# Two buffers instead of one for the stacked keys of an attention

## Chip, core and metric

One core of a Trainium2 chip runs the whole kernel. The metric is the device time of one execution in microseconds. Its median over three runs of the kernel before is 3004.58 us (3000.83 to 3006.28).

## What is computed

A decoder of two layers over 32 sequences of 128 tokens, width 128, 16 heads of 8. Each layer is a self attention, a cross attention over a context of the same size, and a mixture of 8 experts. The two attentions that matter here are the cross attention of layer 0, with a mask, and the self attention of layer 1, with the causal mask alone:

```python
att = jnp.einsum('bhqd,bhkd->bhqk', qp, kp) * (1.0 / jnp.sqrt(jnp.float32(hd)))
m = causal[None, None, :, :] & mask[:, None, :, :]      # layer 1: causal alone
att = jnp.where(m, att, jnp.float32(-1000000000.0))
att = jax.nn.softmax(att, axis=-1)
y = jnp.einsum('bhqk,bhkd->bhqd', att, vp)
y = y.transpose(0, 2, 1, 3).reshape(Bn, Tq, Cn)
return y @ Wo + bo
```

The decoder adds the attention's input to this and normalises each token over its 128 values.

## The kernel before

Six stages run one after the other. Four of them are attentions, and `attention()` builds three: the self attention of layer 0 (with its top 32), and the two above, for which `in_parts` is true. Only these two have the tile `k_st`. In the trace the tiles of the first are named `L_xattn_...` between 880 and 1225 us, and those of the second `L_attn_...` between 1560 and 1905 us. The other two kinds of stage are the pivot attention and the experts.

Within such a stage each engine runs its own program over slots `t`, one batch (sequence) to a slot, and works in one slot on several batches at different steps. A slot has four quads q = 0 to 3, each for four heads.

- ScalarE at q = 1 takes the projected queries and keys of batch t+2 out of the bank, twice: at full width (`qk`) and rounded (`split[:, 0]`), L826 and L828. GpSimd subtracts the two (L537), so that `split` holds a high and a low part of each, and signals `lo_ready`.
- SyncE stores `split` to memory (L448, `parts_stored`), and one slot later fetches it in another order: six transfers, three into `k_st` (L438) and three into `q_st` (L439), each of 32 partitions. They stack high and low parts of the keys and the queries over 96 partitions, so that one product gives the three partial products.
- GpSimd spreads `k_st` over four heads at a time with a mask into `k_bd` (L545, four instructions of 96x512 per batch). The first waits for the six transfers (`stacked`), and all four signal `kbd_ready`. `k_bd` and `q_st` have two halves, for even and odd batches; `k_st` has one.
- TensorE scores a quad (L640), adds the mask with a second product (L646, or L648 for the causal one), transposes the weights of an earlier quad (L665) and weighs the values (L674). At the end of a slot it transposes the outputs (L682) and the next inputs (L591, L593), at q = 1 it projects (L599 to L604) and applies the output weights (L717).
- VectorE finds the maxima (L1108), copies the transposed weights (L1115), and does the normalising and the statistics (L946 to L975: `o_n`, `x_sum`, `stats`, `x_new`). In the stage with a mask it makes `m_add` at a slot's start (L1085).

All order comes from semaphores and from each engine's program order. SyncE's order in slot t is: the loads of batch t+3 (they wait for the transposes of batch t+1 and, with a mask, for its `m_add`), the six fetches of batch t+1, the store of the output of batch t-3, `x_res` of batch t, the store of the parts of batch t+2. In slot 2 of the layer 1 stage it also issues the loads of the experts' weights ahead of the fetches. GpSimd's order in slot t is: `x_bo` of batch t-2 (L524), `split` of batch t+2, `k_bd` 0 and 1 of batch t+1, `var_eps` and `rstd` of batch t-2 (L566, L568), `k_bd` 2 and 3 of batch t+1. PE's scorings in slot t are those of batch t, and its transposes and projections those of batch t+2.

The three waits ahead of the six fetches are L433 to L435: for the parts in memory, for the scorings of two batches before (they read the same half of `q_st`), and for the four `k_bd` of the batch before (they read the one `k_st`).

Of the kernel before, what the change touches and what calls it, by code (L numbers as in the profile page):

```python
# [21 lines left out]
P = 128  # L22
H = 16
HD = 8
NQ = 4
QH = 4
# [38 lines left out]
def wait(eng, sem, batch, each, more):  # L65

    if batch.reg is None and batch.off < 0:
        return
    eng.wait_ge(sem, batch.count(each, more))
# [15 lines left out]
def bcast(ap, axis, n):  # L85

    return ap.unsqueeze(axis).to_broadcast([*ap.shape[:axis], n, *ap.shape[axis:]])
# [97 lines left out]
def attention(nc, name, c, x, kv, out, wq, bq, wk, bk, wv, bv, wo, bo, *,  # L185
# [24 lines left out]
    STACK = 3 * 32  # L210
# [5 lines left out]
    with ExitStack() as ctx:  # L216
        def sb(nm, shape, dt=F32):
            return ctx.enter_context(nc.sbuf_tensor(f"{name}_{nm}", shape, dt))
# [20 lines left out]
        if in_parts:  # L239
            qk = sb("qk", [P, 2, P])  # L240
            split = sb("split", [P, 2, 2, P], F32R)
            q_st = sb("q_st", [STACK, 2, NQ, P], F32R)
            k_st = sb("k_st", [STACK, NQ, P])
            k_bd = sb("k_bd", [STACK, 2, H, P], F32R)
        else:
            q_t = sb("q_t", [P, 2, P])
            k_t = sb("k_t", [P, P])
            k_bd = sb("k_bd", [P, 2, H, P])
# [110 lines left out]
        kbd_ready = sem("kbd_ready")  # L359
# [7 lines left out]
        if in_parts:  # L367
            parts_stored = sem("parts_stored")
            stacked = [sem("stacked0"), sem("stacked1")]
# [19 lines left out]
        with nc.Block() as block:  # L389
            @block.sync  # L390
            def _(sp):
                if rel_bias is not None:
                    sp.dma_start(table[:], rel_bias).then_inc(table_in, 16)

                def load_weights():
                    for n, w in enumerate((wq, wk, wv, wo)):
                        sp.dma_start(w_raw[:, n, :], w).then_inc(weights_in, 16)
                    for n, b in enumerate((bq, bk, bv)):
                        sp.dma_start(bcol[:, n:n + 1], b.rearrange("(p a) -> p a", a=1)).then_inc(weights_in, 16)
                    if gates is not None:  # L400
                        sp.dma_start(bcol[:, 3:4], bcast(gates, 1, HD).unsqueeze(2)).then_inc(weights_in, 16)
                    if add_on_pe:
                        sp.wait_ge(set_pool, 1)
                        sp.dma_start(bo_pad[0:1, :], bo.rearrange("(a n) -> a n", a=1)).then_inc(weights_in, 16)
                    else:
                        sp.dma_start(bo_pad[:], bo.rearrange("(a n) -> a n", a=1).to_broadcast([P, P])).then_inc(weights_in, 16)

                def load_bias():
                    sp.wait_ge(rows_ready, 3)
                    sp.dma_start(bias_rows, rows_sb[:]).then_inc(rows_out, 16)  # L410
                    sp.wait_ge(rows_out, 16)

                    rows = bass.AP(bias_rows.tensor, 0, [[1, P], [bias_rows.shape[1], H], [1, P]])
                    sp.dma_start(bias_sb[:], rows).then_inc(bias_in, 16)

                def slot_in_parts(t):

                    load, stack, split_in, done = t.plus(3), t.plus(1), t.plus(2), t.plus(-3)
                    if load.within(NB):
                        wait(sp, tr_done, t.plus(1), 1, 1)  # L420
                        if mask is not None:
                            wait(sp, m_ready, t.plus(1), 1, 1)
                        sp.dma_start(x_tok[:, load.par, :], x[load.index]).then_inc(tok_in[load.par], 16)
                        if kv is not None:
                            sp.dma_start(kv_tok[:, load.par, :], kv[load.index]).then_inc(tok_in[load.par], 16)
                        if mask is not None:
                            sp.dma_start(m_raw[:, load.par, :], mask[load.index]).then_inc(tok_in[load.par], 16)
                    if t.off == -3:
                        load_weights()
                    if later is not None and t.off == 2:  # L430
                        later.load(sp)
                    if stack.within(NB):
                        wait(sp, parts_stored, stack, 16, 16)  # L433
                        wait(sp, s_done, stack.plus(-2), NQ, NQ)
                        wait(sp, kbd_ready, stack.plus(-1), NQ, NQ)  # L435
                        rows = parts_out[stack.index].rearrange("(j r) n t -> n r j t", j=NQ)
                        for a, (qn, kn) in enumerate(((0, 1), (2, 1), (0, 3))):
                            sp.dma_start(k_st[32 * a:32 * a + 32], rows[kn]).then_inc(stacked[stack.par], 16)  # L438
                            sp.dma_start(q_st[32 * a:32 * a + 32, stack.par].bitcast(F32), rows[qn]).then_inc(stacked[stack.par], 16)  # L439
                    if done.within(NB):  # L440
                        wait(sp, x_ready, done, 1, 1)
                        sp.dma_start(out[done.index], x_new[:, done.par, :]).then_inc(stored[done.par], 16)
                    if t.within(NB):
                        wait(sp, x_bo_ready, t.plus(-2), 1, 1)
                        sp.dma_start(x_res[:, t.par, :], x[t.index]).then_inc(res_in[t.par], 16)
                    if split_in.within(NB):
                        wait(sp, lo_ready, split_in, 1, 1)
                        sp.dma_start(parts_out[split_in.index], split[:].rearrange("p a n t -> p (a n) t").bitcast(F32))\  # L448
                            .then_inc(parts_stored, 16)

                def slot(t):

                    if in_parts:
                        slot_in_parts(t)
                        return
                    if t.reg is None and t.off == -1:
                        load_weights()
                    if t.reg is None and t.off == 0 and rel_bias is not None:
                        load_bias()
                    if later is not None and t.reg is None and t.off == 2:  # L460
                        later.load(sp)
                    load = t.plus(2)
                    if load.within(NB):
                        wait(sp, tr_done, t, 1, 1)
                        if mask is not None:
                            wait(sp, m_ready, t, 1, 1)
                        sp.dma_start(x_tok[:, t.par, :], x[load.index]).then_inc(tok_in[t.par], 16)
                        if kv is not None:
                            sp.dma_start(kv_tok[:, t.par, :], kv[load.index]).then_inc(tok_in[t.par], 16)
                        if mask is not None:  # L470
                            sp.dma_start(m_raw[:, t.par, :], mask[load.index]).then_inc(tok_in[t.par], 16)
                    if t.within(NB):

                        wait(sp, y_done if add_on_pe else x_bo_ready, t.plus(-2), 1, 1)
                        sp.dma_start(x_res[:, t.par, :], x[t.index]).then_inc(res_in[t.par], 16)
                    done = t.plus(-2)
                    if done.within(NB):
                        wait(sp, x_ready, done, 1, 1)
                        sp.dma_start(out[done.index], x_new[:, t.par, :]).then_inc(stored[t.par], 16)

                slots(sp, slot, NB, EARLY)
                for par in range(2):
                    sp.wait_ge(stored[par], 16 * (NB // 2))

            @block.gpsimd
            def _(pool):
# [29 lines left out]
                def slot(t):  # L516
                    for q in range(NQ):
                        if not halved:
                            keep_top(t, q)
                        b = t.plus(-2)  # L520
# [13 lines left out]
                        b = t.plus(2)  # L534
# [4 lines left out]
                        b = t.plus(1)  # L539
                        if in_parts and q >= 2 and b.within(NB):  # L540
                            for j in (0, 1) if q == 2 else (2, 3):
                                if j == 0:
                                    wait_par(pool, stacked, b, 6 * 16)
                                wait(pool, s_done, b.plus(-2), NQ, j + 1)
                                pool.tensor_tensor(k_bd[:, b.par, QH * j:QH * j + QH, :],  # L545
                                                   bcast(k_st[:, j, :], 1, QH),
                                                   bcast(c.quadmask[0:STACK], 2, P), ALU.mult).then_inc(kbd_ready, 1)
                        if not in_parts and q >= 2 and b.within(NB):

# [1784 lines left out]
```

## Time and profile before

| | us |
|---|---|
| median of three runs | 3004.58 |
| the profiled execution | 3001.25 |
| its span, first to last instruction | 2999.5 |

| engine | busy us | share of the span |
|---|---|---|
| VectorE (DVE) | 2462.5 | 82% |
| TensorE (PE) | 2194.7 | 73% |
| GpSimd (POOL) | 2034.0 | 68% |
| ScalarE (ACT) | 1740.8 | 58% |

The page of the profile is read from the shares down to the lines: the busy shares are means over all six stages, so for two of them one has to look into their own stretch of time. A row of the waits says which engine stood idle in front of which line, and what ended it. A row of the timeline gives the start and the duration of an instruction, or of several of one line in a row, and in brackets the idle time ahead of it with its releaser. The granted clock of TensorE is a mean over a stretch as a share of 2.4 GHz; its two levels are 1.2 and 2.4 GHz. The mean over the span is 0.865.

### The profile page before, as it was taken

What the parts mean: (1) busy time and instruction counts of PE and PEld (TensorE: products, weight loads), DVE (VectorE), ACT (ScalarE), POOL (GpSimd) and SP (SyncE); (2) the same over time, 40 slices, a digit from 0 to 9 for tenths busy, and PEclk for the clock granted to TensorE, in tenths of its full rate; (3) what the DMA queues carried; (4) which work ended last, traced back from release to release, by engine and by line L of the source; (5) the groups of instructions that cost most, each with busy time, mean ns of one, the idle gap of its engine ahead of it and who ended that gap; (6) DMA issues with size and microseconds to landing.
All of it is one profiled execution on the core that took longest, in us unless ns stands there. A gap on an engine that the chain in (4) does not pass through costs nothing. (4 is left out here: it accounts for less than half of the span.)

```text
span 2999.5 us, 75132 instructions
## 1 busy us (share of the span) xinstructions
PE 2194.7 (73%) x24633; PEld 1411.5 (47%) x24633; DVE 2462.5 (82%) x10974; ACT 1740.8 (58%) x5608; POOL 2034.0 (68%) x2516
## 2 busy tenths in 40 slices
PE   5676666766647888699986888666676667654998
PEld 2333333333325555477764555344454444433776
DVE  7999999999965877767764777499999999996676
ACT  3444444444436767355545776488888888862454
POOL 5776777777745656455554666399999998965455
PEclk8778778777778999699997999798989998975999
DMA  2000000000003333100003333101111111101000
GB/s 67 9 7 9 9 8 9 7 9 9 7 13 92 102 100 97 40 4 8 8 13 105 93 92 90 35 13 20 23 21 21 21 20 20 20 14 38 4 11 15
DMA packets 223372, 97.68 MB, mean 33 GB/s; under 512 B 89618, under 2 KB 210084, under 8 KB 222884
## 3 DMA queue, kind: packets, MB, share of 16 engines
q1 hardware_dynamic: 222884, 92.06, 11.2%
q8 instruction: 199, 3.26, 0.5%
q14 instruction: 289, 2.37, 0.3%
HBM read 60.51 MB, written 31.47 MB: 31 GB/s over the span
## 5 line engine op out<-in xcount | busy, mean ns | idle before, releaser
L509 POOL TENSOR_SCALAR L_attn_keep<-L_attn_s,L_attn_top 128x128 f32<-128x128 f32 x512 | 300.0, 605 | 227.5 <-DVE L_attn_top L926 227.5
L2131 POOL TENSOR_TENSOR L_ffn_hid_lo<-L_ffn_hid,L_ffn_hid_hi 128x512 fp32r<-128x512 f32 x216 | 279.2, 1293 | 237.1 <-ACT L_ffn_hid_hi L2208 236.9
L1346 POOL TENSOR_SCALAR L_xattn_keep<-L_xattn_s,L_xattn_cut 128x128 f32<-128x128 f32 x512 | 348.0, 697 | 70.3 <-DVEq L1665 70.0
L665 PE MATMUL bank<-ident,L_attn_p 128*128 128x128 f32 x1024 | 184.4, 310 | 209.3 <-POOL L_attn_p L513 209.2
L926 DVE MAX8 L_attn_top<-L_attn_work 128x8 f32<-128x128 f32 x1536 | 331.1, 276 | 0.0
L665 PEld LDWEIGHTS bank<-ident,L_attn_p 128*128 128x128 f32 x1024 | 136.9, 158 | 355.2 <-POOL L_attn_p L513 344.0
L935 DVE MATCH_REPLACE8 L_attn_work<-L_attn_top,L_attn_work 128x128 f32<-128x128 f32 x1024 | 270.3, 274 | 0.0
L2268 DVE TENSOR_TENSOR L_ffn_prod<-L_ffn_silu,bank 128x512 f32<-128x512 f32 x216 | 148.1, 686 | 145.6 <-PE bank L2146 133.1
L2218 ACT ACTIVATE L_ffn_silu<-bank 128x512 f32<-128x512 f32 x216 | 129.1, 598 | 231.6 <-PE bank L2146 229.9
L819 ACT ACTIVATE L_attn_s<-bank 128x512 f32<-128x512 f32 x128 | 76.5, 597 | 267.7 <-PE bank L650 267.6
L545 POOL TENSOR_TENSOR L_attn_k_bd<-L_attn_k_st,quadmask 96x512 fp32r<-96x512 f32 x128 | 130.3, 1038 | 105.0 <-DMA L_attn_q_st<-L_attn_parts 105.0
L802 ACT ACTIVATE L_attn_p<-bank,L_attn_neg_max 128x128 f32<-128x128 f32 x512 | 147.7, 381 | 91.7 <-DVE L_attn_neg_max L1108 88.1
L1435 PE MATMUL bank<-L_xattn_k_bd,L_xattn_q 128*128 128x512 f32 x256 | 152.9, 682 | 62.2 <-POOL L_xattn_k_bd L1363 40.6
L545 POOL TENSOR_TENSOR L_xattn_k_bd<-L_xattn_k_st,quadmask 96x512 fp32r<-96x512 f32 x128 | 131.0, 1044 | 99.5 <-DMA L_xattn_q_st<-L_xattn_parts 99.5
L644 PE MATMUL bank<-L_attn_k_bd,L_attn_q_t 128*128 128x512 f32 x256 | 196.7, 862 | 0.5 <-POOL L_attn_k_bd L560 0.5
L802 ACT ACTIVATE L_xattn_p<-bank,L_xattn_neg_max 128x128 f32<-128x128 f32 x512 | 147.6, 380 | 82.9 <-DVE L_xattn_neg_max L1108 78.6
L650 PE MATMUL bank<-L_attn_bias_sb,flip 128*128 128x512 f32 x256 | 179.9, 794 | 0.0
L802 ACT ACTIVATE L_attn_p<-L_attn_s,L_attn_neg_max 128x128 f32<-128x128 f32 x512 | 162.4, 391 | 26.3 <-DVE L_attn_neg_max L939 26.2
L513 POOL TENSOR_TENSOR L_attn_p<-L_attn_p,L_attn_keep 128x512 f32<-128x512 f32 x128 | 162.4, 1269 | 19.9 <-POOL L_attn_keep L509 19.9
L1451 PE MATMUL bank<-ident,L_xattn_p 128*128 128x128 f32 x512 | 95.8, 316 | 107.5 <-POOL L_xattn_p L1353 105.2
L1525 ACT ACTIVATE L_xattn_p<-L_xattn_s,L_xattn_neg_max 128x128 f32<-128x128 f32 x512 | 172.8, 478 | 0.0
L1353 POOL TENSOR_TENSOR L_xattn_p<-L_xattn_p,L_xattn_keep 128x512 f32<-128x512 f32 x128 | 162.7, 1271 | 14.6 <-POOL L_xattn_keep L1346 0.6
(325 smaller groups left out, 7527.1 us busy)
## 6 DMA issues: line engine op xcount, KB each, us to landing
L_xattn_parts<-L_xattn_split SPq DMA_DIRECT2D x32, 256.0 KB, 2.2
L_attn_parts<-L_attn_split SPq DMA_DIRECT2D x32, 256.0 KB, 2.3
L_xattn_k_st<-L_xattn_parts SPq DMA_DIRECT2D x96, 64.0 KB, 2.0
L_xattn_q_st<-L_xattn_parts SPq DMA_DIRECT2D x96, 64.0 KB, 2.0
L_attn_k_st<-L_attn_parts SPq DMA_DIRECT2D x96, 64.0 KB, 2.0
L_attn_q_st<-L_attn_parts SPq DMA_DIRECT2D x96, 64.0 KB, 2.0
x_after<-L_attn_x_new SPq DMA_DIRECT2D x64, 64.0 KB, 1.6
L_xattn_x_tok<-x_after SPq DMA_DIRECT2D x64, 64.0 KB, 2.1
```

Of the source, the lines that this page charges most:

```text
L509: op = pool.tensor_scalar(keep[:, h, :], s_sb[:, j, h, :], least, None, ALU.is_ge)
L545: pool.tensor_tensor(k_bd[:, b.par, QH * j:QH * j + QH, :], bcast(k_st[:, j, :], 1, QH), bcast(c.quadmask[0:STACK], 2, P), ALU.mult).then_ ...
L644: mm = pe.matmul(dst, lhs, k_bd[:, b.par, QH * j:QH * j + QH, :], start=True, stop=not added)
L650: mm = pe.matmul(dst, c.flip[:], bias_sb[:, QH * j:QH * j + QH, :], start=False, stop=True)
L665: mm = pe.transpose(PT[j % 2][:, P * h:P * h + P], p_sb[:, j, h, :], c.ident[:])
L802: op = act.activation(p_sb[:, j, h, :], src, ACT.Exp, bias=neg_max[:, j, h:h + 1])
L926: op = dve.max(top8[:, j, h, r, :], src[:, j, h, :])
L935: op = dve.match_replace(out=work[:, j, h, :], in_to_replace=top8[:, j, h, r, :], in_values=(work if r else s_sb)[:, j, h, :], imm_value=T ...
L1346: op = pool.tensor_scalar(keep[:, h, :], s_sb[:, b.par, j, h, :], cut[:, j, h:h + 1], None, ALU.is_ge)
L1353: pool.tensor_tensor(p_sb[:, j, :, :], p_sb[:, j, :, :], keep[:], ALU.mult).then_inc(p_ready, 1)
L1525: op = act.activation(p_sb[:, j, h, :], s_sb[:, b.par, j, h, :], ACT.Exp, bias=neg_max[:, j, h:h + 1])
L2131: pool.tensor_tensor(hid_lo[:, n % 2, :], hid[:, n % 2, :], hid_hi[:, n % 2, :].bitcast(F32), ALU.subtract).then_inc(hid_lo_ready, 1)
```

## The change

`k_st` gets a second half, and the transfers write, and the `k_bd` instructions read, the half of the batch's parity. SyncE's wait for `kbd_ready` goes from the batch before to two batches before. Nothing else is changed; the stages without `in_parts` don't have this code.

```diff
-            k_st = sb("k_st", [STACK, NQ, P])
+            k_st = sb("k_st", [STACK, 2, NQ, P])
...
                         wait(sp, parts_stored, stack, 16, 16)
                         wait(sp, s_done, stack.plus(-2), NQ, NQ)
-                        wait(sp, kbd_ready, stack.plus(-1), NQ, NQ)
+                        wait(sp, kbd_ready, stack.plus(-2), NQ, NQ)
                         rows = parts_out[stack.index].rearrange("(j r) n t -> n r j t", j=NQ)
                         for a, (qn, kn) in enumerate(((0, 1), (2, 1), (0, 3))):
-                            sp.dma_start(k_st[32 * a:32 * a + 32], rows[kn]).then_inc(stacked[stack.par], 16)
+                            sp.dma_start(k_st[32 * a:32 * a + 32, stack.par], rows[kn]).then_inc(stacked[stack.par], 16)
...
                                 pool.tensor_tensor(k_bd[:, b.par, QH * j:QH * j + QH, :],
-                                                   bcast(k_st[:, j, :], 1, QH),
+                                                   bcast(k_st[:, b.par, j, :], 1, QH),
                                                    bcast(c.quadmask[0:STACK], 2, P), ALU.mult).then_inc(kbd_ready, 1)
```

## Rows read from the trace of the kernel before

**Rows 1.** By tile, the scoring of both stages: count, ns min/median/max, first and last start.
```profile
L640 PE MATMUL bank<-L_xattn_k_bd,L_xattn_q_st x128: 467/482/796, 914.9 to 1212.5; 96*128 96x512 f32 x128
...
L640 PE MATMUL bank<-L_attn_k_bd,L_attn_q_st x128: 473/495/796, 1593.7 to 1894.3; 96*128 96x512 f32 x128
...
L_attn_parts<-L_attn_split SPq DMA_DIRECT2D x32, 256.0 KB, 2.3
```

**Rows 2.** The waits of TensorE and of SyncE: us in total, times, longest.
```profile
PE bank L640 <- POOL L_attn_k_bd L545: 32.8, 26, 5.5
PE bank L640 <- POOL L_xattn_k_bd L545: 26.2, 23, 3.1
...
SPq L69 <- POOL L_attn_k_bd L545: 139.9, 31, 7.7
SPq L69 <- POOL L_xattn_k_bd L545: 89.6, 31, 5.1
...
SPq L69 <- DVE L_xattn_m_add L1085: 23.1, 16, 3.0
```

**Rows 3.** Timeline, one lap in the layer 1 stage: start, duration, engine, line.
```profile
1703.67 0.32 SPq L438 DMA_DIRECT2D L_attn_k_st<-L_attn_parts  x1
...
1703.96 0.72 POOL L537 TENSOR_TENSOR L_attn_split<-L_attn_qk,L_attn_split 128x256 fp32r<-128x256 f32 x1
...
1705.92 0.43 SPq L439 DMA_DIRECT2D L_attn_q_st<-L_attn_parts  x1
...
1706.35 0.18 DVE L963 BATCH_NORM_AGGREGATE L_attn_mv<-L_attn_stats 128x2 f32<-128x6 f32 x1
...
1707.35 0.43 SPq L448 DMA_DIRECT2D L_attn_parts<-L_attn_split  x1
...
1707.96 2.04 POOL L545 TENSOR_TENSOR L_attn_k_bd<-L_attn_k_st,quadmask 96x512 fp32r<-96x512 f32 x2 [3.28 <-DMA L_attn_q_st<-L_attn_parts]
...
1709.05 0.50 PE L640 MATMUL bank<-L_attn_k_bd,L_attn_q_st 96*128 96x512 f32 x1 [0.93 <-POOL L_attn_k_bd L545]
...
1710.74 2.04 POOL L545 TENSOR_TENSOR L_attn_k_bd<-L_attn_k_st,quadmask 96x512 fp32r<-96x512 f32 x2
...
1712.86 0.32 SPq L438 DMA_DIRECT2D L_attn_k_st<-L_attn_parts  x1
```

**Rows 4.** Timeline, scorings at a slot's ends: layer 1 stage, then two of layer 0.
```profile
1714.38 0.50 PE L640 MATMUL bank<-L_attn_k_bd,L_attn_q_st 96*128 96x512 f32 x1
...
1681.14 0.51 PE L640 MATMUL bank<-L_attn_k_bd,L_attn_q_st 96*128 96x512 f32 x1 [1.06 <-POOL L_attn_k_bd L545]
...
1688.00 0.49 PE L640 MATMUL bank<-L_attn_k_bd,L_attn_q_st 96*128 96x512 f32 x1
...
1690.69 0.48 PE L640 MATMUL bank<-L_attn_k_bd,L_attn_q_st 96*128 96x512 f32 x1
...
1032.64 0.49 PE L640 MATMUL bank<-L_xattn_k_bd,L_xattn_q_st 96*128 96x512 f32 x1
...
1035.44 0.48 PE L640 MATMUL bank<-L_xattn_k_bd,L_xattn_q_st 96*128 96x512 f32 x1
```

**Rows 5.** Stretches of low clock, with PEclk third from last; sums: layer 0, layer 1.
```profile
1681.20:1684.60 3.40, 3.40 (x20) 2.45 (x21) 1.83 (x3) 1.49 (x5) 3.32 (x5) 0.57 0.07 17
...
1619.80:1630.00 10.20, 5.76 (x27) 3.98 (x27) 2.84 (x4) 2.63 (x9) 5.28 (x8) 0.52 0.24 65
...
sum 34.00, PE 30.47 PEld 20.01 DVE 16.92 ACT 13.38 POOL 30.23; mean PE 3.81 PEld 2.50 DVE 2.11 ACT 1.67 POOL 3.78
...
sum 30.60, PE 25.44 PEld 17.09 DVE 14.21 ACT 11.91 POOL 24.65; mean PE 3.63 PEld 2.44 DVE 2.03 ACT 1.70 POOL 3.52
```

**Rows 6.** By tile, two VectorE lines of the layer 0 stage: ns min/median/max.
```profile
L1085 DVE SCALAR_TENSOR_TENSOR L_xattn_m_add<-L_xattn_m_raw,causal x32: 278/282/1045, 895.5 to 1195.6; 128x128 bf16<-128x128 uint8 x32
...
L975 DVE TENSOR_SCALAR L_xattn_x_new<-L_xattn_x_sum,L_xattn_mv,L_xattn_rstd x32: 335/837/1181, 942.3 to 1223.5; 128x128 f32<-128x128 f32 x32
```

**Rows 7.** Timeline of GpSimd behind the loads of the experts' weights.
```profile
1623.15 2.03 POOL L545 TENSOR_TENSOR L_attn_k_bd<-L_attn_k_st,quadmask 96x512 fp32r<-96x512 f32 x2 [7.91 <-DMA L_attn_q_st<-L_attn_parts]
```

## Prediction

> **What bounds the kernel now.** The change touches two of the six stages: the cross attention of layer 0 and the self attention of layer 1. I read first where each begins and ends, by the scoring matmuls: 914.9 to 1212.5 us (297.6) and 1593.7 to 1894.3 us (300.6) [rows 1]. Each is 31 laps of one batch and the three further quads of the last batch, 5.33 us (next paragraph), so a lap is (297.6 - 5.33) / 31 = 9.43 us in the first and 9.52 us in the second. I call a lap of the loop over batches a slot.
>
> Next I read who waits. TensorE waits 26.2 and 32.8 us for `k_bd`, and SyncE waits 89.6 and 139.9 us for the same `k_bd` in its wait at L435 (the profile puts it under the helper's L69), before it fetches the stacks [rows 2]. Both facts belong to one ring, which the timeline of the second stage shows link by link [rows 3]: the last `k_bd` of a batch ends, SyncE issues the six fetches of the next batch from 1703.67 to 1705.92 (2.25 us to the last start), that lands and GpSimd starts at 1707.96 (2.04), two `k_bd` run (2.04), variance and rstd follow until 1710.74 (0.74), two more `k_bd` run until 1712.78 (2.04), and at 1712.86 the next fetch starts (0.08). Sum 9.19, and 1703.67 to 1712.86 is 9.19. The ring has no slack in it: fetch and use of the single `k_st` alternate. It is the bound of an ordinary slot here, not an engine's work.
>
> What would bound without it is TensorE's own order. Its four scorings of a slot start at 1709.05 and 1714.38 for the first and last, 5.33 us apart [rows 3, 4]. From the last scoring to the next batch's first takes 2.69 us where `k_bd` had long been there (1688.00 to 1690.69), and 2.80 in the first stage with its second transpose (1032.64 to 1035.44) [rows 4]. That gives free slots of 5.33 + 2.69 = 8.02 and 5.33 + 2.80 = 8.13 us.
>
> **Two further costs sit in the 9.43 and 9.52.** One is TensorE's clock. From 1681.20 the granted clock is 0.57 over 3.4 us, that is the 1.2 GHz level for nearly all of it; it fell right after a scoring that had waited 1.06 us for `k_bd` [rows 4, 5]. In that slot the last scoring comes 1688.00 - 1681.14 = 6.86 us after the first instead of 5.33: a fall costs 1.53. The stretches at the low level add up to 34.0 us in the first stage and 30.6 in the second [rows 5], ten and nine times 3.4. The other is the load of the experts' weights in the second stage, which delays one fetch: GpSimd idles 7.91 us there [rows 7] where an ordinary slot has 3.28 [rows 3], so 4.6 are lost, and TensorE then runs 10.2 us at a clock of 0.52 [rows 5], worth up to 3 x 1.53 = 4.6.
>
> **The change part by part.**
> - *The wait in front of the fetches* goes back from `k_bd` of the batch before to that of two before. That one is a whole slot old, so it never holds. What is late next on SyncE: `parts_stored` of the same batch. The store is issued at 1707.35 in its slot [rows 3] and takes some 2.3 us to land [rows 1]; it is then at 1709.65, and the fetch now starts at 1712.86. So even with the store where it is the fetch could come 3.2 us earlier. The store itself waits behind six fetches and two other issues on SyncE and can move up to the end of the split, 1704.69 [rows 3].
> - *The wait for `s_done`* of two batches before is met: those scorings lie a full slot back.
> - *The order on GpSimd* is unchanged: x_bo, split, two `k_bd`, rstd, two `k_bd`. With the first scoring of the slot at 0 (1699.86 for the slot drawn in [rows 3], which is 9.19 before 1709.05), the split ends at 4.83. The early fetch in a slot of 8.02: the store goes out at 4.83, lands at 7.1, which is -0.9 of the next slot; five issues later and 2.04 on, at 3.5, it has landed. So the first `k_bd` no longer waits for data but for the split, starts at 4.85 and ends at 5.9. The scoring wants it at 8.02. Slack 2.1 us, for the third and fourth `k_bd` more. Variance and rstd come only behind the statistics, which end at 1706.53, that is 6.7 [rows 3]; two `k_bd` after the split end at 6.9 anyway, rstd at 7.7, and the last pair near 9.7, 1.7 into the next slot, before the split there. GpSimd idles 3.28 of its 9.19 us [rows 3], so its work is 5.9 per slot: no bound.
> - *Queued behind the fetches on SyncE*: the store of the output, the load of `x_res`, the next parts. They move up with the fetches. The ring that replaces the old one, parts, landing, six fetches, two issues, parts, is 2.3 + 8 x 0.475 = 6.1 us, under 8.02.
> - *The address of `k_st`*, even or odd half: same shapes, same counts, so 0 us for 128 `k_bd` and 96 fetches per stage. More on-chip memory, no instruction. Below nothing it cannot be.
>
> **The sum.** First stage: 31 x (9.43 - 8.13) = 40.3 us. Second: 31 x (9.52 - 8.02) = 46.5, less the weights' delay that stays, 4.6 + 4.6 = 9.2: 37.3. This takes all other falls of the clock as gone, since the fall shown began where TensorE had waited for `k_bd`, and that wait goes. Together 77.6. I take off 3 us because GpSimd and VectorE hold each other up at new places (0.1 per slot of the first stage), 3 for fetches that land late and now and then reach through the slack, and 2 for a clock fall that stays. That leaves 69.6. The profiled execution has a span of 2999.5 and took 3001.25, so 2931.7; it lies 3.3 under the median of the three runs, 3004.58, and from that I get 2935.
>
> **The mask's rule on SyncE, weighed.** In the first stage the loads of a slot wait for `m_add` of the next batch, and the fetches are queued behind them. SyncE waits 23.1 us for it already now, 16 times [rows 2]. `m_add` takes 0.28 at its median and up to 1.045, `x_new` 0.335 at its least and 0.837 at its median [rows 6]: the long ones have a `k_bd` on GpSimd beside them. With `k_bd` moved earlier this can hit `m_add` in each slot. The ring is then m_add, three loads and five fetches issued (8 x 0.475 = 3.8), landing 2.04, two `k_bd` 2.08, hold released 0.2: 8.12 us, level with the 8.13 of TensorE. The Trainium skill, page "SBUF — State Buffer", section "Who interferes with whom", says of this that a VectorE instruction with two inputs in on-chip memory, or in a two-port mode, and a GpSimd instruction exclude each other for the whole instruction. By that rule the hold could be up to a `k_bd` for `m_add` and for `x_new` each; the trace agrees in size with 1.045 against 0.28.
>
> **The rivals.**
> 1. *The clock keeps falling.* The falls might come of what TensorE does at each slot's end, with the wait or without it. Then only the waits go: 26.2 + 32.8 = 59.0, less 4.6 for the weights and 3 each for holds and late fetches: 48.4, giving 2956. For it: falls are far rarer than waits, so a wait alone doesn't make one. Against: the fall shown follows a wait.
> 2. *The mask gates the first stage.* If `m_add` and `x_new` are held by 0.76 and 0.84 - 0.335 = 0.50 and half of that reaches the ring or TensorE, a slot is 8.13 + 0.63 = 8.76, the first stage gains 20.8 instead of 40.3, less the same deductions: 2955. For it: the ring is level with TensorE. Against: the median of `m_add` is 0.28, so most are not held now.
> 3. *Nothing is freed.* If `parts_stored` arrives with the old `k_bd`, the fetch stays. It was worked out above as 3.2 us earlier, so this needs a store that takes over 5 us. 3004.
> 4. *Slower: the clock falls in every slot.* A denser order moves TensorE's pauses against the stretches in which the clock is set. One fall per slot adds 1.53: slots of 9.66 and 9.55, so 31 x (9.66 - 9.43) + 31 x (9.55 - 9.52) + 9.2 of the weights = 17.3 us slower, 3022. It decides above 1.3 us of loss per slot, nearly one fall in each; now there are 19 stretches in 62 slots. Against it: less idle, not more.
>
> **How the numbers follow.** Forecast 0.62, rival 1 0.14, rival 2 0.14, rival 3 0.05, rival 4 0.03; 0.02 for a loss of another kind. A time within 0.2% (6 us) is about what this measurement can't tell from no change. Faster 0.91, same 0.05, slower 0.04. Low end: the full 77.6 and a weights' delay that shrinks by 5 us, 2922. High end: rivals 1 and 2 with some 8 us more of late fetches each, 2964; that leaves out rivals 3 and 4 and some of the edges.
>
> **What would show each step.** Right: in the profile after, SyncE's wait for `k_bd` at L435 is gone, its fetches start 3 us or more ahead of the end of the last `k_bd` of the batch before, TensorE's wait for `k_bd` falls from 26.2 and 32.8 to under 8 each, slots read 8.0 and 8.1 to 8.3 us, the low-clock stretches shrink from 34.0 and 30.6 to under 15 in all beside the weights. Rival 1 shows as slots of 8.0 with many 9.5 between; rival 2 as a first stage whose slot is 8.6 or more with long `m_add` and SyncE waiting for it; rival 3 as unchanged fetch times. Wrong would be a wait I did not price: `stored`, `x_ready` on SyncE ahead of the parts, or fetches that land in 3 us instead of 2.

## The result, and the profile after

The changed kernel takes 2920.31 us (median of 4 runs, 2917.78 to 2923.34), against 3003.45 for the kernel before (median of 4, 3000.83 to 3006.28). The ratio is 0.972, 95% interval 0.9704 to 0.9736: 83.1 us less. The forecast was 2935, range 2922 to 2964; the change brings 13.5 us more than the 69.6 worked out, and the time lies 1.7 us under the range; 1.1 of these 1.7 are the median of the kernel before, 3004.58 when the forecast was made and 3003.45 with its fourth run. The profiled execution took 2923.34 us with a span of 2921.6.

The scorings of both stages by tile, then the waits on them and of SyncE, of the changed kernel (they answer to [rows 1] and [rows 2]):

```profile
L640 PE MATMUL bank<-L_xattn_k_bd,L_xattn_q_st x128: 467/482/793, 912.9 to 1171.3; 96*128 96x512 f32 x128
...
L640 PE MATMUL bank<-L_attn_k_bd,L_attn_q_st x128: 472/481/797, 1552.9 to 1809.4; 96*128 96x512 f32 x128
```

```profile
PE bank L640 <- POOL L_attn_k_bd L545: 6.9, 2, 3.5
...
PE bank L640 <- POOL L_xattn_k_bd L545: 4.4, 5, 3.0
...
SPq L69 <- DVE L_xattn_m_add L1085: 61.7, 28, 3.8
SPq L448 <- POOL L_attn_split L537: 47.7, 30, 8.6
SPq L442 <- DVE L_attn_x_new L975: 35.8, 25, 6.4
SPq L438 <- DMA L_attn_parts<-L_attn_split: 26.1, 30, 3.7
```

The layer 0 stage spans 258.4 us instead of 297.6, the layer 1 stage 256.5 instead of 300.6: 39.2 + 44.1 = 83.3, the whole gain as these two profiles have it (among profiles of an unchanged stage the span differs by 3 to 4 us, see the last section). SyncE's wait for `k_bd` (89.6 and 139.9 us) is gone from the list. In its place SyncE waits for the mask's `m_add`, for the split, for `x_new` ahead of the store of the output, and for the parts in memory. The wait for `x_new` was there 4 times and 16.7 us in all before; the prediction named it as one that it had not priced.

The timeline of an ordinary slot of the layer 1 stage after (it answers to [rows 3]):

```profile
1689.56 0.47 PE L640 MATMUL bank<-L_attn_k_bd,L_attn_q_st 96*128 96x512 f32 x1
1689.68 0.73 POOL L537 TENSOR_TENSOR L_attn_split<-L_attn_qk,L_attn_split 128x256 fp32r<-128x256 f32 x1 [2.02 <-ACT L_attn_split L828]
...
1690.37 2.03 POOL L545 TENSOR_TENSOR L_attn_k_bd<-L_attn_k_st,quadmask 96x512 fp32r<-96x512 f32 x2
1690.43 0.32 SPq L448 DMA_DIRECT2D L_attn_parts<-L_attn_split  x1
...
1692.49 0.32 SPq L438 DMA_DIRECT2D L_attn_k_st<-L_attn_parts  x1
...
1693.20 2.04 POOL L545 TENSOR_TENSOR L_attn_k_bd<-L_attn_k_st,quadmask 96x512 fp32r<-96x512 f32 x2
...
1693.68 0.48 PE L640 MATMUL bank<-L_attn_k_bd,L_attn_q_st 96*128 96x512 f32 x1
...
1697.56 0.48 PE L640 MATMUL bank<-L_attn_k_bd,L_attn_q_st 96*128 96x512 f32 x1
1697.67 0.73 POOL L537 TENSOR_TENSOR L_attn_split<-L_attn_qk,L_attn_split 128x256 fp32r<-128x256 f32 x1 [2.02 <-ACT L_attn_split L828]
```

The fetch starts 2.75 us ahead of the end of the last `k_bd` (1692.49 against 1695.24), where it used to follow it. The first `k_bd` comes straight behind the split and has no idle time in its row; GpSimd's idle time, 3.28 us for the fetch before, is now 2.02 for ScalarE. The scoring of 1693.68 is the first of its slot and waits for nothing. The scoring of 1697.56 is the same quad as that of 1689.56, one slot later: a slot is 8.00 us. The fetch of 1692.49 comes 2.06 us behind the store of the parts (1690.43), and the store comes right behind the split (1689.68 + 0.73).

The length of each slot in us, from its first scoring to that of the next slot, worked out from the timeline's first scorings of all 32 batches:

```
layer 0 before: 8.4 8.6 8.4 9.8 10.2 9.7 9.0 9.6 9.7 9.0 9.3 9.2 9.7 9.0 10.0 9.3 9.7 9.2 9.3 10.4 10.9 9.4 9.2 9.7 9.0 9.3 9.5 9.7 9.0 10.2 9.8
layer 0 after:  8.4 8.3 8.1 8.1 8.1 8.1 8.5 8.1 8.1 8.1 8.1 8.6 8.1 8.1 8.1 8.1 8.3 8.1 8.1 8.1 8.1 8.7 8.1 8.5 8.1 8.1 9.0 8.1 8.1 7.9 7.2
layer 1 before: 8.4 8.4 13.7 10.9 8.6 9.3 9.3 9.6 9.3 9.6 9.2 9.2 9.2 9.2 9.2 9.5 9.6 9.1 9.2 10.0 9.6 9.2 9.3 9.3 10.3 9.2 9.3 9.3 9.4 10.2 9.2
layer 1 after:  7.0 7.7 11.8 10.3 8.0 8.0 8.0 8.0 8.0 (8.00 up to slot 28) 7.9 7.2
```

The clock over the two stages (PEclk, third from last), before and after:

```profile
914.90:1212.50 297.60, 255.09 (x2195) 167.03 (x2195) 227.88 (x458) 212.00 (x743) 183.30 (x245) 0.93 0.33 96
1593.70:1894.30 300.60, 251.85 (x2165) 163.25 (x2165) 214.94 (x428) 206.05 (x743) 182.13 (x245) 0.93 0.32 95
```

```profile
912.90:1171.30 258.40, 237.68 (x2194) 158.09 (x2194) 233.98 (x458) 209.80 (x743) 183.61 (x245) 0.98 0.37 111
1552.90:1809.40 256.50, 232.97 (x2165) 155.11 (x2165) 202.34 (x428) 204.28 (x743) 182.60 (x245) 0.98 0.38 111
```

And two VectorE lines of the layer 0 stage (they answer to [rows 6]), with `x_new` of the layer 1 stage between them:

```profile
L1085 DVE SCALAR_TENSOR_TENSOR L_xattn_m_add<-L_xattn_m_raw,causal x32: 281/842/1145, 893.5 to 1159.3; 128x128 bf16<-128x128 uint8 x32
...
L975 DVE TENSOR_SCALAR L_attn_x_new<-L_attn_x_sum,L_attn_mv,L_attn_rstd x32: 337/340/1062, 1582.1 to 1820.2; 128x128 f32<-128x128 f32 x32
...
L975 DVE TENSOR_SCALAR L_xattn_x_new<-L_xattn_x_sum,L_xattn_mv,L_xattn_rstd x32: 339/884/1161, 939.6 to 1182.0; 128x128 f32<-128x128 f32 x32
```

`m_add` at its median went from 0.282 to 0.842: it is now held in most slots, as rival 2 had it. Yet the slots read 8.1. The six slots of 8.35 to 9.01 in the middle of the layer 0 stage each hold an issue on SyncE of 1.3 to 1.8 us where 0.43 is the median: five of the six are a fetch, one is a load.

### The profile page after: what moved, and what is told of

Its sections match the earlier page's. It is cut to its first block and busy times, and to the rows that moved or that the text cites. A ratio compares the mean times of both kernels' runs of the same rounds, so it can differ in the third digit from the quotient of the medians.

```text
span 2921.6 us, 75130 instructions
## 1 busy us (share of the span) xinstructions
PE 2178.6 (75%) x24633; PEld 1413.8 (48%) x24633; DVE 2456.8 (84%) x10974; ACT 1735.8 (59%) x5608; POOL 2031.5 (70%) x2516
## 5 line engine op out<-in xcount | busy, mean ns | idle before, releaser
L926 DVE MAX8 L_attn_top<-L_attn_work 128x8 f32<-128x128 f32 x1536 | 340.7, 302 | 0.0
L935 DVE MATCH_REPLACE8 L_attn_work<-L_attn_top,L_attn_work 128x128 f32<-128x128 f32 x1024 | 276.6, 300 | 0.0
L545 POOL TENSOR_TENSOR L_xattn_k_bd<-L_xattn_k_st,quadmask 96x512 fp32r<-96x512 f32 x128 | 130.7, 1042 | 51.8 <-DMA L_xattn_q_st<-L_xattn_parts 51.8
L1451 PE MATMUL bank<-ident,L_xattn_p 128*128 128x128 f32 x512 | 100.8, 329 | 83.3 <-POOL L_xattn_p L1353 81.3
L1535 ACT ACTIVATE L_xattn_v_side<-bank,L_xattn_side 128x128 f32<-128x128 f32 x512 | 148.3, 397 | 19.1 <-DVE L_xattn_side L1619 19.1
```

The source lines that it names most:

```text
L926: op = dve.max(top8[:, j, h, r, :], src[:, j, h, :])
L935: op = dve.match_replace(out=work[:, j, h, :], in_to_replace=top8[:, j, h, r, :], in_values=(work if r else s_sb)[:, j, h, :], imm_value=T ...
```

## The experiments

**Each stage alone, and the halves without the new wait.** From the changed kernel, SyncE's wait is:

```diff
-                        wait(sp, kbd_ready, stack.plus(-2), NQ, NQ)
+                        wait(sp, kbd_ready, stack.plus(-2 if mask is not None else -1), NQ, NQ)   # layer 0 alone
+                        wait(sp, kbd_ready, stack.plus(-1 if mask is not None else -2), NQ, NQ)   # layer 1 alone
+                        wait(sp, kbd_ready, stack.plus(-1), NQ, NQ)                               # halves, old wait
```

> The change for the layer 0 stage alone; in the layer 1 stage SyncE waits for k_bd of the batch before, as before. My theory is that the two stages gain independently: the layer 0 stage's scorings span 258 us instead of 297.6 and its low-clock stretches vanish, the layer 1 stage stays at 300.6 with about 30 us of low clock. Total 3003.5 - 39 = 2964. Rival, that the gain sits mostly in the layer 1 stage or in an interplay of the two: 2975 or more.

> The change for the layer 1 stage alone. Theory: the layer 0 stage stays at 297.6 with 34 us of low clock, the layer 1 stage goes from 300.6 to 256.5, total 3003.5 - 44 = 2959. If the two gains add up, this and the run with layer 0 alone together save the 83 us of the whole change, to within 5.

> The two halves of k_st, but SyncE's wait as before, for k_bd of the batch before. Theory: the addresses cost and bring nothing, 3003 within 0.2%, both stages at 9.4 to 9.5 us per slot. Rival: the fetch into a half that nobody reads is itself quicker, or spaces the accesses better, which would give 5 us or more.

Layer 0 alone: 2965.55 us, ratio to before 0.9869 (0.985 to 0.9887). Layer 1 alone: 2962.94, ratio 0.986 (0.9841 to 0.9879). The kernel before, beside them on the chip, had 3005.63. The savings, 40.1 and 42.7, sum to 82.8, against 83.1 for the whole: they add up, and the rival of an interplay is out. The stage that has the change spans 258.3 and 257.3 us, the other keeps 299.3 and 296.3; layer 0 alone first, then layer 1 alone:

```profile
L640 PE MATMUL bank<-L_xattn_k_bd,L_xattn_q_st x128: 472/481/793, 913.2 to 1171.5; 96*128 96x512 f32 x128
...
L640 PE MATMUL bank<-L_attn_k_bd,L_attn_q_st x128: 472/488/796, 1553.4 to 1852.7; 96*128 96x512 f32 x128
```

```profile
L640 PE MATMUL bank<-L_xattn_k_bd,L_xattn_q_st x128: 472/482/796, 913.1 to 1209.4; 96*128 96x512 f32 x128
...
L640 PE MATMUL bank<-L_attn_k_bd,L_attn_q_st x128: 472/481/793, 1588.4 to 1845.7; 96*128 96x512 f32 x128
```

The halves with the old wait: 3007.01, ratio 1.0001 (0.9991 to 1.0011), and SyncE's waits are back:

```profile
SPq L69 <- POOL L_attn_k_bd L545: 138.8, 31, 7.0
SPq L69 <- POOL L_xattn_k_bd L545: 96.6, 31, 5.1
```

So the other half of the tile costs and brings nothing by itself that could be measured; the gain is the wait.

**TensorE's wait filled with work, in the kernel before.**

```diff
+                    if in_parts and j == 0:
+                        wait(pe, exp_done, b.plus(-1), NQ, NQ - 1)
+                        for _ in range(4):
+                            pe.matmul(S[0][:], c.identbig[:], bcast(c.causal[:], 1, QH), start=True, stop=True)
                     wait(pe, kbd_ready, b, NQ, j + 1)
```

> The kernel before, with four extra matmuls of 128x512 (bf16, into the bank that the scoring overwrites) ahead of TensorE's wait for the first k_bd of each slot; they add work that the output does not need and leave the ring k_bd, fetch, k_bd as it is. Theory A, that TensorE's idle wait is what lets its clock fall: the low-clock stretches of the two stages (34.0 and 30.6 us) shrink to under 10 each while the slots stay at the ring's 9.2, so 292 and 296 us for the stages, 2990 in all. Theory B, that what TensorE does at each slot's end lowers the clock whether it waits or not: 30 us or more stay in each stage and the time is 3003 or more.

2998.53 us, ratio 0.998 (0.997 to 0.999). The two stages by stretch:

```profile
914.80:1209.50 294.70, 268.52 (x2319) 169.13 (x2319) 223.10 (x458) 209.99 (x744) 181.69 (x245) 0.99 0.33 97
1591.70:1889.30 297.60, 265.31 (x2290) 165.75 (x2290) 216.17 (x428) 204.22 (x744) 181.70 (x245) 0.99 0.33 96
```

Theory A holds for the clock: with the wait filled, and nothing else done about it, the clock is 0.99 instead of 0.93, and beside the first few us of each stage, which are at 1.2 GHz in every profile here, no stretch at the low level is left. Rival 1 is out. But the stages span 294.7 and 297.6, and not 292 and 296: the slots keep a median of 9.25 and 9.23 and a mean of 9.35 and 9.45. That is 2.9 and 3.0 less than in the profile before, and no more than profiles differ by themselves: the layer 0 stage with its old wait spans 294.6 to 297.6 us in the four profiles that have it unfilled. One of these, the run with the halves and the old wait, has a mean clock of 0.96 there instead of 0.93 and still spans 297.1. In the whole time the filling brings 7.1 us (3005.63 against 2998.53). In the kernel before a fall of the clock was mostly hidden by the ring, since TensorE had some 1 us of waiting to lose first. What the mean has over the ring's 9.2 are slots of 10 us, there without any fall of the clock. Of the eight slots over 9.9 us in this run, one has the weights, and each of the other seven holds an issue on SyncE of 1.3 to 2.0 us instead of 0.43: six fetches and one store of the parts. Loads of 1.7 to 2.3 us, which come ahead of the ring's wait, made no slot longer than 9.41. From its timeline, with the scorings of the slot of 10.36:

```profile
1686.10 0.50 PE L644 MATMUL bank<-L_attn_k_bd,L_attn_q_st 96*128 96x512 f32 x1 [0.37 <-POOL L_attn_k_bd L545]
...
1690.28 1.51 SPq L439 DMA_DIRECT2D L_attn_q_st<-L_attn_parts  x1
...
1696.46 0.50 PE L644 MATMUL bank<-L_attn_k_bd,L_attn_q_st 96*128 96x512 f32 x1 [1.22 <-POOL L_attn_k_bd L545]
```

The issue's 1.08 us too many come out as 10.36 - 9.2 = 1.16 in the slot.

**Three more fetches per batch, in both kernels.** In the loop over `a` there is a third transfer into a tile of its own, and GpSimd waits for nine instead of six:

```diff
+                            sp.dma_start(spare[32 * a:32 * a + 32, stack.par], rows[kn]).then_inc(stacked[stack.par], 16)
                             sp.dma_start(k_st[...
...
-                                    wait_par(pool, stacked, b, 6 * 16)
+                                    wait_par(pool, stacked, b, 9 * 16)
```

> The kernel before with three more fetches of 64 KB per batch ahead of the others, into a spare tile, extra work that the output does not need. SyncE's issue of them is 3 x 0.475 = 1.43 us in the ring. Theory: the ring has no slack, so each slot of both stages grows by the whole 1.43, to 10.6 at the median; the stages span 342 and 345 us, 3092 in all. Rival, that TensorE or another engine paces the slots of the kernel before: growth under half of that.

> The changed kernel with the same three more fetches per batch. Theory: the layer 1 stage has the slack for them (the ring over the parts would be 6.1 + 1.43 = 7.5, under 8.0), so its slots stay at 8.00. The layer 0 stage has none, since there the ring over the mask was put at 8.12: with 1.43 more its slots go to 9.5. If the ring over the mask is shorter than that, its slots stay at 8.1 or land between. Total about 2920 + 31 x 1.4 = 2963.

The kernel before, with them: 3102.61 us (2 runs, ratio 1.0315, 1.0273 to 1.0357). The changed kernel, with them: 2944.80 (2 runs, ratio to the kernel before without them 0.9791, 0.9754 to 0.9828). By tile, first the one and then the other:

```profile
L642 PE MATMUL bank<-L_xattn_k_bd,L_xattn_q_st x128: 472/502/796, 916.3 to 1262.7; 96*128 96x512 f32 x128
...
L642 PE MATMUL bank<-L_attn_k_bd,L_attn_q_st x128: 472/502/796, 1646.9 to 1991.7; 96*128 96x512 f32 x128
```

```profile
L642 PE MATMUL bank<-L_xattn_k_bd,L_xattn_q_st x128: 472/482/793, 915.8 to 1189.2; 96*128 96x512 f32 x128
...
L642 PE MATMUL bank<-L_attn_k_bd,L_attn_q_st x128: 465/481/796, 1569.5 to 1830.8; 96*128 96x512 f32 x128
```

In the kernel before the stages go to 346.4 and 344.8 us, median slots 10.77 and 10.73: 1.4 and 1.5 more than 9.37 and 9.26, all of the 1.43 added (three issues of 0.475, the usual distance from one start to the next). The ring has no slack: shown. In the changed kernel the layer 1 slots stay at 8.01 at the median: the cover is there. The layer 0 slots go to 8.65 at the median, not 9.5 as I expected, and scatter from 8.12 to 9.64. This expectation missed. The timeline of the changed kernel, without the three more, shows how the ring over the mask runs there:

```profile
1067.16 2.03 POOL L545 TENSOR_TENSOR L_xattn_k_bd<-L_xattn_k_st,quadmask 96x512 fp32r<-96x512 f32 x2 [1.98 <-DMA L_xattn_q_st<-L_xattn_parts]
1068.19 1.15 DVE L1085 SCALAR_TENSOR_TENSOR L_xattn_m_add<-L_xattn_m_raw,causal 128x128 bf16<-128x128 uint8 x1
...
1075.16 2.04 POOL L545 TENSOR_TENSOR L_xattn_k_bd<-L_xattn_k_st,quadmask 96x512 fp32r<-96x512 f32 x2 [1.46 <-DMA L_xattn_q_st<-L_xattn_parts]
1076.33 1.02 DVE L1085 SCALAR_TENSOR_TENSOR L_xattn_m_add<-L_xattn_m_raw,causal 128x128 bf16<-128x128 uint8 x1
```

`m_add` starts while the second `k_bd` of the pair runs and ends with it, 2.18 us after the pair's start (1069.34 - 1067.16). From there to the next pair are 5.82 us of issues and landing. The lap is 2.18 + 5.82 = 8.00, as 1075.16 - 1067.16, and lies just under TensorE's 8.11. `m_add` itself starts 7.73 to 7.77 us after the slot's first scoring, wherever the pair stands. With three more fetches the pair comes later against it. Where `m_add` then meets the second `k_bd`, a lap reads 9.4 and more (9.43 from 1070.70), as expected; where it meets the first, it ends 1.19 after the pair's start and a lap can be as short as 8.4 (8.40 from 958.07); and in other slots it ends before the pair and is not held (0.28). The 8.65 is the middle of this mixture, and not the length of one ring.

**Fetches ahead of the loads.** In `slot_in_parts` the block `if load.within(NB)`, with its waits and its one to three loads, goes behind the block `if stack.within(NB)`.

> The changed kernel with SyncE's six fetches put ahead of the loads of x, the context and the mask in each slot, so that they no longer stand behind the wait for the mask's m_add. Theory: the ring over the mask is a bound only where an issue on SyncE takes 1.2 us or more, 7 of the 31 slots of the layer 0 stage (8.34 to 9.01 against 8.11). Its slots then all read 8.1, the stage spans 256 instead of 258.4, the total falls by 2 to 3. In the layer 1 stage, without a mask, nothing of the slots changes; the weights' loads come behind the fetch of batch 3 only if moved, and they are not. Rival, that the uneven slots come of late landings for whatever order: 258 stays.

> The fetches ahead of the loads, and again three more fetches per batch. With the fetches behind the mask these made the layer 0 slots 8.65 at the median. If that was the ring over the mask, the slots now come back to 8.1 and the stage to 258 or less; if it was the length of SyncE's or the transfers' own work, they stay at 8.6.

With it alone 2914.18 us, ratio 0.9699 (0.9682 to 0.9715); the changed kernel beside it had 2921.27. The layer 0 stage spans 253.9 and its ordinary slots read 8.09 to 8.12 but for one of 8.30, where the changed kernel had six between 8.35 and 9.01, and beside it on this chip seven between 8.21 and 8.98:

```profile
L640 PE MATMUL bank<-L_xattn_k_bd,L_xattn_q_st x128: 466/481/775, 913.5 to 1167.4; 96*128 96x512 f32 x128
```

Fetches whose issue takes 1.3 to 2.2 us are still in this stage (1.72 at 977.71, 2.18 at 1099.02), but their slots are no longer late: with the wait for the mask behind them they have slack. The two first slots are shorter too, 14.8 us together against 15.9 in the changed kernel beside it; in the first profile of the changed kernel they had 16.7, so they differ between executions, and I don't claim them for the order. Of the 7.1 us, 3.6 are in the layer 0 stage and 1.0 in layer 1; the rest lies in later stages whose code is the same, and is not claimed for the order. With the three more fetches, though, 2961.84 (2 runs, ratio 0.9855, 0.9836 to 0.9875), where the old order had 2944.80 on another chip, and the layer 0 slots go to 8.87 at the median. I had expected 8.1 or 8.6, so this missed too. What TensorE waits for then is no longer `k_bd`:

```profile
PE bank L593 <- DMA L_xattn_m_raw<-in_mask_BxSxS_bf_dram: 22.5, 18, 6.8
...
PE bank L642 <- POOL L_xattn_k_bd L547: 1.3, 1, 1.3
```

The loads now stand inside the ring over the parts, instead of under the parts' landing: 2.2 to land, and 9 fetches, 3 loads and 2 more issues at 0.475 make 8.85. With six fetches the same sum is 7.43, under 8.1, so there the order pays. The sum meets the median, but it is an account and was not tried by itself. The run can't tell whether the mask had made the 8.65, as the new order has a ring of its own.

**The experts' weights at another place.**

```diff
-                    if later is not None and t.off == 2:
+                    if later is not None and t.off == NB - 1:
```

> The kernel before, with the loads of the layer 1 experts' weights moved from slot 2 to slot 31 of the layer 1 attention, where SyncE has nothing left to fetch. It measures the weights' delay, which the prediction put at 9.2 us in both kernels. Theory now, from the kernel before's own slots 2 and 3 (13.74 and 10.85 against 9.2): about 6 us of it can be had, so the stage spans 294 instead of 300.6. The prediction's figure would give 291.5.

> The changed kernel with the weights' loads moved in the same way. Its slots 2 and 3 read 11.76 and 10.32 against 8.00, so the delay is 6.1 us, not the 9.2 of the prediction: the stage spans 250 to 251 instead of 256.5, the total falls by 6. The prediction's figure would give 247.

Before: 3003.48, ratio 0.9985 (0.9972 to 0.9998), the layer 1 stage 296.9 us. After: 2915.52, ratio 0.9697 (0.9668 to 0.9725), the stage 250.5:

```profile
L640 PE MATMUL bank<-L_attn_k_bd,L_attn_q_st x128: 472/481/793, 1553.5 to 1804.0; 96*128 96x512 f32 x128
```

In the changed kernel the weights' delay is 6.0 us (256.5 - 250.5), or 5.2 from the last two runs below (255.6 - 250.4), and not 9.2. For the kernel before the two profiles give 300.6 - 296.9 = 3.7, and its 294 was missed; but with the weights in slot 2 and the old wait that stage spans 296.8 and 299.3 in other runs here, so the 3.7 can't be told from the scatter. How the delay arises in the changed kernel, at the place of the weights:

```profile
1579.39 0.80 PE L640 MATMUL bank<-L_attn_k_bd,L_attn_q_st 96*128 96x512 f32 x1 [3.52 <-POOL L_attn_k_bd L545]
```

```profile
1577.60:1584.40 6.80, 5.01 (x23) 3.33 (x24) 2.36 (x3) 2.08 (x8) 5.15 (x7) 0.50 0.25 72
```

TensorE waits 3.52 us for `k_bd`, and its clock is at the low level for 6.8 us, the first 1.8 of them inside that wait. The two slots are 3.8 and 2.3 us longer than 8.00.

**The change again, and the two additions together.** The last run is the changed kernel with the fetches ahead of the loads and the weights in slot 31.

> The changed kernel once more, beside the others of this group on one chip. 2920 within 5, both attention stages at 258.4 and 256.5 us; what differs lies in the other stages.

> Both: the weights' loads in slot 31 and the fetches ahead of the loads. The two touch different stages and should add: layer 0 stage 256, layer 1 stage 250.5, 2912 in all, 5 to 9 under the changed kernel.

The change again: 2921.27, ratio 0.9717 (0.9701 to 0.9733), stages 257.5 and 255.6. Both additions: 2907.90, ratio 0.9678 (0.9662 to 0.9694), stages 253.9 and 250.4, the best time here: 13.4 under the change beside it on the same chip, where 5 to 9 were expected. The stages account for 8.8 of that (3.6 and 5.2); the rest lies in the other stages, whose code is the same.

## Why the prediction was right or wrong

- *The ring is the bound, and the changed wait frees it: right.* The old wait brings all of it back, and 1.43 us more in the ring gives 1.4 to 1.5 more per slot.
- *The free slots of 8.02 and 8.13: right.* They read 8.00 in every slot of layer 1 from the fifth to the last but two, and 8.10 to 8.14 in 21 of the 31 of layer 0. The clock no longer falls in them: beside the first 4 to 10 us of each stage and the 6.8 at the weights, no stretch at the low level is left.
- *GpSimd starts behind the split, slack for the third and fourth `k_bd`: right* in layer 1. In layer 0 it still idles for the fetch, 51.8 us over 29 slots, without harm to TensorE. The fetch starts 2.75 us ahead of the end of the last `k_bd`, not "3 us or more": it waits for the parts in memory, and these for the split. The wait for `x_new` that was not priced came 25 times in layer 1, and the slots are 8.00 all the same.
- *The step that failed is the sum's last one, the terms for the weights and the deductions.* The forecast saving was 69.6, the measured one 83.1. In layer 1 the sum was 31 x 8.02 + 5.33 + 9.2 = 263.2, and 256.5 is the span, 6.7 less. Of these, 3.2 are "the weights' delay that stays, 4.6 + 4.6 = 9.2": slots 2 and 3 were 3.8 and 2.3 longer than the others. The slot with the pause lost 3.8 us and not 4.6, and the next one, at the low clock, 2.3 and not 4.6: the low level lasted 6.8 us instead of 10.2, and began inside the pause, where it costs nothing. The first two slots were 1.4 shorter than full ones, the last two 0.9, the last quads 0.7, and the 25 others 0.5 together: I had taken the ends of a stage for full slots. In layer 0 the sum was 31 x 8.13 + 5.33 = 257.4, and 258.4 is the span. Here the six late slots lost 2.9 and the first two 0.4, while the last two slots and the last quads were 1.8 shorter. Against this stand the 8 us that I took off for both stages. About 3 came, as late fetches in layer 0; the 3 for holds between GpSimd and VectorE and the 2 for a fall of the clock were not needed.
- *The low end of the range* had 5 us more for the weights and nothing deducted, 2922, a saving of 82.6 against the 83.1 measured. It left out the short first and last slots.
- *"A fall costs 1.53", as a part of the 9.43 and 9.52: wrong as an account, without harm to the sum.* It is right for TensorE's own row, but filling the wait took all these falls away and brought 3 us per stage at most, instead of ten or nine times 1.53. Beside the ring's 9.2, the kernel before loses time when the issue of a fetch takes 1.1 to 1.6 us instead of 0.43; this has no cover in the ring. The forecast did not need the split, since it goes from measured slots to free slots.
- *Rival 1, falls that stay:* out, by the clock of 0.98 after the change and by the filled wait. *Rival 2, the mask:* the hold came (0.842 at the median against 0.282) and its price did not. The ring was sized right, 8.12 forecast and 8.00 read from 1067.16 to 1075.16, and it stays just under TensorE's 8.11. What failed in the rival is that it added the hold to the slot; the hold lies inside the ring. That `m_add` is held by GpSimd agrees with the rule of the Trainium skill, page "SBUF — State Buffer", section "Who interferes with whom", that a VectorE instruction with two inputs in on-chip memory contends with a GpSimd instruction that reads there. A held VectorE instruction costs time only where its slack is gone: an ordinary slot reads 8.11 with it, and late fetches come out in the slot there, but neither in layer 1 nor with the fetches ahead of the wait for the mask. *Rival 3 and 4:* out by the times.

## What to carry to other kernels

A fetch that waits for the last reader of a single buffer closes a ring through the issuing queue, the transfer and the reader. Add up its links from one lap of the timeline: if they give the period exactly, the buffer is the bound, whatever the shares of busy time say, and a second half is worth the period minus the next bound's free lap, read from a lap in which nothing waited.
Waits summed for one engine understate such a ring (59.0 us against 83 gained), as each delay of that engine hides some of them; and an irregular issue in the ring comes out in the slot, about in full here, while it costs less or nothing once there is slack. When the loads have to move in a queue's order, sum the new ring too: the same move of the loads gained 3.6 us in its stage with six fetches and lost 13.4 with nine (286.8 against 273.4).

## What the runs showed of the hardware that was not expected

An ordinary issue of a fetch on SyncE takes 0.43 us, but one in many takes 1.1 us or more: five of the 192 in the layer 0 stage of the changed kernel, each some 41 us after the one before, up to 1.83 us. Loads and stores have such issues too. One such row, in its layer 1 stage:

```profile
1686.25 1.58 SPq L438 DMA_DIRECT2D L_attn_k_st<-L_attn_parts  x1
```

The slot around it is 8.00 us all the same. What causes them was not tried.

The stages behind the two attentions have the same code in both kernels, and their clock and time still differ; the profiled executions before and after, from the last scoring to the end:

```profile
1894.30:2999.50 1105.20, 769.32 (x16180) 541.15 (x16176) 920.77 (x4250) 778.82 (x2837) 845.05 (x996) 0.89 0.09 19
```

```profile
1809.40:2921.60 1112.20, 788.40 (x16180) 559.57 (x16176) 921.77 (x4250) 778.33 (x2837) 842.59 (x996) 0.86 0.09 19
```

They took 1105.2 us at a mean clock of 0.89 and 1112.2 at 0.86; the change again took 1111.5 at 0.86. That is why the two spans differ by 77.9 us only, while the stages differ by 83.3 and the medians by 83.1. It is no effect of the change: the halves with the old wait had 1113.0 and the old kernel with the weights late 1114.8, so the 1105.2 is the shortest of all. The two attentions scatter as well: with the old wait layer 0 spans 294.6 to 297.6 us in four profiles, and layer 1, with the weights in slot 2, 296.8 to 300.6 in three. The profile before is the longest in both. A few us of one profile against another say nothing about a change unless the stage is looked at, and there too they have to be clear of this scatter.
